# A decoder layer over eight batches on one core: the cross-attention output turned on VectorE in 32x32 blocks, the norms' 1e-5 added on GpSimd, more warm-up matmuls, and new orders on all engines

## The chip, the core and the metric

One NeuronCore of a Trainium2 chip runs the whole kernel. The metric is device time in microseconds, the median of the runs shown.

## What is computed

`x` is 8 x 256 x 128, the context has the same shape. One layer of a decoder: linear self-attention, softmax cross-attention with a causal mask (16 heads of 8), and a routed feed-forward part, each behind a layer norm and each added back to `x`.

```
def _layernorm(x, axis=-1, eps=1e-05):
    m = jnp.mean(x, axis=axis, keepdims=True)
    v = jnp.var(x, axis=axis, keepdims=True)
    return (x - m) / jnp.sqrt(v + eps)
...
        scores = jnp.einsum('bhqd,bhkd->bhqk', q, k) * scale
        scores = jnp.where(causal, scores, -jnp.inf)
        attn = jax.nn.softmax(scores, axis=-1)
        out = jnp.einsum('bhqk,bhkd->bhqd', attn, v)
        out = out.transpose(0, 2, 1, 3).reshape(B, S, H * Dh)
        return out @ Wo.T
...
    x = x + _L0_attn_ref(_layernorm(x, axis=-1), ...)
    x = x + _L0_xattn_ref(_layernorm(x, axis=-1), ctx_1024, ...)
    x = x + _L0_ffn_ref(_layernorm(x, axis=-1), ...)
```

## The kernel before

One step of the program works on one batch of 256 rows (two tiles of 128). Each engine has its own list of steps, written out by hand in the table `ORDER` (a word is step.batch.part), and `program` (L174) calls the steps in that order; within an engine nothing overtakes. Between engines semaphores count finished steps. Eight batches are in flight one behind the other: while batch b is in cross-attention, later batches are in self-attention and earlier ones in the feed-forward part.

The steps that matter here, for one batch:

- Norms 1, 2 and 3 (in front of the three parts). VectorE takes `stats` and `var` (L735): mean and variance, and then, as a third instruction (L747), `vareps` = variance + 1e-5. GpSimd raises it to the power -0.5 in `rstd` (L475), VectorE normalises (`norm`, L763).
- Self-attention: `self_x_t`, `self_q1`, `self_kv`, `self_sum`, `self_out`, `self_o_t`, `self_proj` on TensorE, with copies on ScalarE and `phi`, `kvsum`, `div1`, `x1` on VectorE between them. For batch 0 each is followed by a pair of warm-up matmuls (`keep_warm`, `warm`, L939: identity times identity into `soft_pair`); eleven more stand at the start.
- Scores: q and k are split into three bfloat16 parts, stacked by DMA on SyncE's queue (L363; the third parts of the first batches on GpSimd's). `max` computes the scores in five units into `max_pair`, VectorE takes the row maxima (`reduce`, L832), `maxrow` turns them, two DMAs on each half write them back (`send_max`). Then `soft` computes the scores again in five units into `soft_pair`, shifted by the maxima, and ScalarE exponentiates (`exp`, L641). Both pairs of banks have one copy each: the next unit waits for the reader of the last.
- Values: `pv` multiplies the exponentials by the values into the one bank `pv_bank`, with rows = (pair of heads, value and sum columns) and columns = queries. ScalarE copies the bank out (`outT`, L654), TensorE turns it in four 128x128 transposes (`out_t`, L1115), VectorE divides by the sums in two instructions (`div2`, L850 and L855), TensorE turns the result back in two transposes (`o2_t`, L943), ScalarE copies that (`o2T`, L660), and `o_proj` multiplies by the output weights. VectorE adds the residual (`x2`, L864), which frees `pv_bank` for the next batch.
- Feed-forward: norm 3, `ffn_x_t`, `ffn_router`, two halves of `ffn_gate_up`, `ffn_hid_t`, `ffn_down`, with the choice of experts (`route`, `gate`, `times_up`, `finish`) on VectorE and the convolution, the weighing and the skip sums (`conv`, `hid`, `skip`, `base`) on GpSimd.

The two ends of the turning, before:

```
nc.scalar.copy(outT[b.par][:, :, :].rearrange("p g q -> p (g q)"), bank_of("pv", b)[:, :]).then_inc(outT_done, 1)
...
ins = nc.tensor.transpose(bank_of("pv", b)[:, (2 * t + g) * P:(2 * t + g + 1) * P], outT[b.par][:, g, t * P:(t + 1) * P],
                          ident[:, :])
```

## Time and profile before

| | us |
|---|---|
| median of 3 runs | 179.17 |
| lowest and highest of the runs | 177.8 and 180.55 |
| span of the profiled execution, first to last instruction | 179.1 |

The page gives the busy time of each engine as a share of the span; "PEld" is the loading of weights, which runs beside the matmuls. A busy TensorE is not one at its peak, since the ends of its pipelined matmuls are modelled. An instruction's idle time is put down to the one that released it. The chain is followed back from the last instruction of the kernel. For an fp32 matmul the trace holds two records, for a transpose one.

### The profile page before, as it was taken

To read this page: it belongs to the slowest core of one execution; us is meant where nothing else is said; L and a number is where in the kernel's file an instruction comes from. 1 tells how busy PE (TensorE), PEld (TensorE's weight loads), DVE (VectorE), ACT (ScalarE), POOL (GpSimd) and SP (SyncE) were. 2 spreads that over 40 slices of the span, in tenths; PEclk is the share of its full clock that TensorE was granted. 3 is DMA by queue.
4 is the path that set the end of the run, shared out by engine and by line. 5 is a ranking of instruction groups with operands and counts; after the bars stand their busy time and mean duration, and the time that the engine had idled before them with its cause. 6 is when DMAs were issued, how large, how long until landed. Compare 5 with 4: busy or idle time off the path is not lost.

```text
span 179.1 us, 7215 instructions
## 1 busy us (share of the span) xinstructions
PE 159.0 (89%) x2682; PEld 117.8 (66%) x2682; DVE 141.6 (79%) x464; ACT 126.9 (71%) x283; POOL 87.9 (49%) x171
## 2 busy tenths in 40 slices
PE   6999497887888989999999999999799999998663
PEld 6978365564566766776788667877377668675343
DVE  2335979999976999999899899889878765868831
ACT  7266379673974768977866888847947879974670
POOL 4534667325103411356364275142744475698893
PEclk9999879999999999999999999999999999999999
DMA  5557113220332321320330133122310001010102
GB/s 133 175 207 224 40 48 96 73 60 18 93 76 49 80 66 37 91 63 9 81 91 18 38 76 78 35 62 51 77 37 29 7 6 31 2 33 0 33 0 59
DMA packets 19594, 11.11 MB, mean 62 GB/s; under 512 B 3188, under 2 KB 19188, under 8 KB 19560
## 3 DMA queue, kind: packets, MB, share of 16 engines
q1 hardware_dynamic: 19368, 10.26, 21.7%
q8 instruction: 21, 0.34, 0.9%
...
HBM read 3.10 MB, written 1.05 MB: 23 GB/s over the span
## 4 chain that ended last, share of the span: by engine, by line
PE 62%; ACT 10%; issue 9%; DMA 6%; POOL 4%; DVE 4%; SPq 3%; ACTq 0%; POOLq 0%; DVEq 0%
PE self_bank L939 13%; PE pv_bank L939 12%; PE max_pair L939 8%; PE cross_bank L939 7%; PE soft_pair L939 7%; PE ffn_bank L939 7%; DMA bproj_all<-bproj_dram 4%; ACT probs L641 3%; PE self_bank L943 2%; SPq L363 2%; PE pv_bank L1115 2%; DMA qs<-qparts 1%; ACT hidT L711 1%; ACT vs L634 1%; DVE negmax L832 1%
## 5 line engine op out<-in xcount | busy, mean ns | idle before, releaser
L832 DVE TENSOR_REDUCE negmax<-max_pair 128x4 f32<-128x1024 f32 (+3 forms) x56 | 49.9, 915 | 6.8 <-PE max_pair L939 6.7
L641 ACT ACTIVATE probs<-soft_pair 128x1024 f32<-128x1024 f32 x40 | 41.1, 1027 | 9.8 <-PE soft_pair L939 9.3
L475 POOL TENSOR_TENSOR rstd<-vareps,exponent 128x2 f32<-128x2 f32 x24 | 17.2, 719 | 29.0 <-DVE vareps L747 28.7
L939 PE MATMUL pv_bank<-probs,vs 128*32 128x128 f32 (+3 forms) x512 | 19.0, 301 | 0.2 <-DVE x L864 0.2
L516 POOL TENSOR_TENSOR shared<-shared,tapped 128x256 f32<-128x256 f32 x24 | 17.6, 733 | 2.2 <-ACT tapped L675 1.5
L939 PEld LDWEIGHTS pv_bank<-probs,vs 128*32 128x32 f32 x512 | 13.4, 110 | 5.7 <-issue 1.8
L939 PE MATMUL max_pair<-ks,qs 64*64 64x128 bf16 (+3 forms) x512 | 15.9, 230 | 0.0
L939 PE MATMUL soft_pair<-qs,ks 64*64 64x128 bf16 (+3 forms) x512 | 15.8, 230 | 0.0
L939 PE MATMUL max_pair<-later_key,eye 64*64 64x128 bf16 (+1 forms) x224 | 11.2, 237 | 4.6 <-DMA qs<-qparts 1.4
L939 PEld LDWEIGHTS max_pair<-later_key,eye 64*64 64x64 bf16 x224 | 5.3, 105 | 11.4 <-issue 5.0
L524 POOL TENSOR_TENSOR hid<-hraw,cw 128x256 f32<-128x256 f32 x16 | 9.8, 613 | 5.4 <-DVE hraw L917 4.0
L763 DVE TENSOR_SCALAR xn<-x,mv,rstd 128x128 f32<-128x128 f32 x32 | 11.8, 413 | 0.2
L939 PE MATMUL soft_pair<-earlier_query,eye 64*64 64x128 bf16 (+1 forms) x224 | 11.0, 233 | 0.9 <-ACT probs L641 0.7
L675 ACT ACTIVATE tapped<-x3T,W 128x256 f32<-128x256 f32 x24 | 11.6, 501 | 0.0
L939 PE MATMUL soft_pair<-ident 128*128 128x128 f32 x50 | 9.6, 351 | 1.7 <-POOL ident L400 1.7
L939 PEld LDWEIGHTS max_pair<-ks,qs 64*64 64x64 bf16 x512 | 11.0, 107 | 0.0
L939 PEld LDWEIGHTS soft_pair<-qs,ks 64*64 64x64 bf16 x512 | 11.0, 107 | 0.0
L939 PE MATMUL ffn_bank<-W,x3T 128*128 128x8 f32 (+1 forms) x32 | 10.8, 432 | 0.0
L939 PEld LDWEIGHTS soft_pair<-ident 128*128 128x128 f32 x50 | 9.1, 264 | 1.8 <-POOL ident L400 1.7
L543 POOL TENSOR_TENSOR skip<-skip,x 128x256 f32<-128x256 f32 x8 | 5.8, 728 | 8.9 <-ACT skip L697 8.9
L494 POOL TENSOR_TENSOR kparts<-krest,kparts 128x256 bf16<-128x256 f32 x8 | 5.4, 670 | 9.5 <-ACT kparts L622 9.5
L494 POOL TENSOR_TENSOR qparts<-qrest,qparts 128x256 bf16<-128x256 f32 x8 | 5.4, 673 | 8.6 <-ACT qparts L622 8.6
...
## 6 DMA issues: line engine op xcount, KB each, us to landing
...
qs<-maxparts SPq DMA_DIRECT2D x32, 4.0 KB
...
```

Of the source, the lines that this page charges most:

```text
L363: sp.dma_start(tile[b.third][slot:P:8, :, :], parts[n][b.par][:, part, :]).then_inc(arrived[n][b.third], 16)
L475: nc.gpsimd.tensor_tensor(t["rstd"][b.par][:, :], t["vareps"][:, :], exponent[:, :], ALU.pow).then_inc(rstd_done[n], 1)
L494: nc.gpsimd.tensor_tensor(parts[n][b.par][:, 2, :], rest[n][b.par][:, :], parts[n][b.par][:, 1, :], ALU.subtract).then_inc(lo_done[n], 1)
L516: nc.gpsimd.tensor_tensor(shared[b.par][:, :], shared[b.par][:, :], tapped[b.par][:, j - 1, :], ALU.add).then_inc(shared_done, 1)
L524: nc.gpsimd.tensor_tensor(hid[b.par][:, t, :].rearrange("p (e i) -> p e i", e=EM), hid0[b.par][:, t, :].rearrange("p (e i) -> p e i", e=EM ...
L543: nc.gpsimd.tensor_tensor(skip[b.par][:, :, :], skip[b.par][:, :, :], x2[b.par][:, :, :], ALU.add).then_inc(skip_done, 1)
L641: nc.scalar.activation(probs[b.par][u][:, :, :], soft_pair[:, :].rearrange("p (r x) -> p r x", r=2), ACT.Exp).then_inc(exp_done, 1)
L675: nc.scalar.activation(tapped[b.par][:, i, :], x3T[b.par][:, i + 1:i + 1 + S], ACT.Copy, scale=w["conv"][:, i + 1:i + 2]).then_inc(tapped_ ...
L763: nc.vector.tensor_scalar(t["out"][b.par][:, i, :], source(n, b)[:, i, :], t["mv"][b.par][:, i, 0:1], t["rstd"][b.par][:, i:i + 1], ALU.su ...
L832: nc.vector.tensor_reduce(negmax[:, :, first:first + n, t], of_unit(max_pair, 64 * t + 64, n, at), AX.X, ALU.max, negate=True).then_inc(ma ...
L939: return nc.tensor.matmul(out, lhsT, rhs, start=start, stop=stop, skip_group_check=True)
L943: ins = nc.tensor.transpose(bank[:, i * P:(i + 1) * P], source[:, i, :], ident[:, :])
```

## The change

1. The turning of the cross output. `outT`, `out_t`, `o2_t` and `o2T` are gone, on ScalarE and TensorE. In their place `div2` has four instructions on VectorE: a transpose of all 128 x 512 of `pv_bank` in place, in 32x32 blocks; the reciprocal of the sums and the product as before; and a transpose of the 128 x 256 product in 32x32 blocks into `o2T`, from which `o_proj` multiplies. The rows of the output weights are ordered anew on the host so that blocks suffice.
2. The norms. `vareps` moves from VectorE's `var` into GpSimd's `rstd`, in front of the power, for all 24 norms.
3. Twelve steps `fill` on TensorE, each a pair of warm-up matmuls into `soft_pair`, all in front of the first `soft` unit; they wait for nothing.
4. The lists of all five engines are written anew.

```diff
-            def copy_outT(b, _):
...
-            def copy_o2T(b, _):
...
-            def divide_out2(b, product):
...
+            def divide_out2(b, i):
+
+                blocks = bank_of("pv", b)[:, :].rearrange("p (n c) -> p n c", c=VW)
+                done = 4 * b.c + i
+                if i == 0:
+                    dve.wait_ge(pe_pv, b.count(2, 2))
+                    nc.vector.transpose(bank_of("pv", b)[:, :], bank_of("pv", b)[:, :]).then_inc(o2_steps, 1)
+                    return
+                dve.wait_ge(o2_steps, done)
+                if i == 1:
+                    nc.vector.reciprocal(rden2[:, :, :], blocks[:, :, 16:32:8]).then_inc(o2_steps, 1)
+                elif i == 2:
+                    nc.vector.tensor_tensor(o2[:, :, :].rearrange("p n (u d) -> p n u d", u=2),
+                                            blocks[:, :, 0:16].rearrange("p n (u d) -> p n u d", u=2),
+                                            rden2[:, :, :].unsqueeze(3).to_broadcast([P, H, 2, D]), ALU.mult).then_inc(o2_steps, 1)
                 else:
                     if b.since(2):
-                        dve.wait_ge(pe_o2_t, b.count(1, -1))
...
+                        dve.wait_ge(pe_o, b.count(1, -1))
+                    nc.vector.transpose(o2T[b.par][:, :].rearrange("p (n x) -> p n x", x=32),
+                                        o2[:, :, :].rearrange("p (r n) c -> p n r c", r=2)).then_inc(o2_steps, 1)
...
             def o_proj(b, _):
-                pe.wait_ge(o2T_done, b.count(1, 1))
+                pe.wait_ge(o2_steps, b.count(4, 4))
...
+                    pool.wait_ge(mv_done[n], b.count(2, 2))
+                    if b.since(1):
+                        pool.wait_ge(rstd_done[n], b.count(1))
+                    nc.gpsimd.tensor_scalar(t["vareps"][:, :], t["mv"][b.par][:, :, 1], 1e-5, None, ALU.add).then_inc(vareps_done[n], 1)
...
-                    dve.wait_ge(mv_done[n], b.count(2, 2))
-                    if b.since(1):
-                        dve.wait_ge(rstd_done[n], b.count(1))
-                    nc.vector.tensor_scalar(t["vareps"][:, :], t["mv"][b.par][:, :, 1], 1e-5, None, ALU.add).then_inc(vareps_done[n], 1)
...
+            def fill(_, __):
...
+                warm(WARM_STEP)
...
-        self_x_t.0.0 self_q1.0.0 self_x_t.1.0 self_kv.0.0 self_q1.1.0 cross_k.0.0 self_sum.0.0 self_kv.1.0 self_out.0.0
+        self_x_t.0.0 self_x_t.1.0 self_q1.0.0 self_q1.1.0 self_kv.0.0 self_kv.1.0 cross_k.0.0 self_sum.0.0
```

VectorE where batch 0's output is divided, before (L832 is `reduce`; L850 and L855 are `div2`; L864 is `x2`):

```order
L832 TENSOR_REDUCE negmax<-max_pair 128x2x2
L850 RECIPROCAL rden<-pv_bank 128x32
L855 TENSOR_TENSOR o_0<-pv_bank,rden 128x256
L743 BN_AGGR mv_0<-stats 128x2 x2
L747 TENSOR_SCALAR vareps<-mv_0 128x2
L832 TENSOR_REDUCE negmax<-max_pair 128x2x2 x2
L822 SCALAR_TENSOR_TENSOR krest<-cross_bank,kparts 128x256
L864 TENSOR_TENSOR x_0<-pv_bank,x_0 128x256
```

and now:

```order
L730 BN_STATS stats<-xin 128x6 x2
L826 TENSOR_REDUCE negmax<-max_pair 128x2x2 x2
L793 RECIPROCAL rden<-den 128x32
L798 TENSOR_TENSOR o<-self_bank,rden 128x256
L843 STREAM_TRANSPOSE pv_bank<-pv_bank 128x512
L847 RECIPROCAL rden<-pv_bank 128x32
L849 TENSOR_TENSOR o<-pv_bank,rden 128x256
L855 STREAM_TRANSPOSE o2T<-o 128x256
L826 TENSOR_REDUCE negmax<-max_pair 128x2x2 x2
L863 TENSOR_TENSOR x_0<-pv_bank,x_0 128x256
L741 BN_AGGR mv_1<-stats 128x2 x2
```

(Line numbers of the changed kernel are a few lower.) The two instructions of `div2` have become four in a row, and the next `reduce` stands behind the fourth. `vareps` no longer stands behind `BN_AGGR`.

TensorE behind the last half of the last batch's values (`pv_bank<-probs,vs 32x128`), up to `o_proj` of that batch (`pv_bank<-W,o2T`), before:

```order
L939 MATMUL pv_bank<-probs,vs 32x128 x8
L939 MATMUL ffn_bank<-W,hidT 128x128 x2
L939 MATMUL ffn_bank<-ident,shared 128x128
L939 MATMUL ffn_bank<-W,hidT 128x128 x2
L939 MATMUL ffn_bank<-ident,shared 128x128
L1115 MATMUL pv_bank<-ident,outT 128x128 x4
L943 MATMUL cross_bank<-ident,xn_0 128x128 x2
L939 MATMUL self_bank<-W,x3T 128x512
L939 MATMUL cross_bank<-W,x3T 128x8 x2
L943 MATMUL pv_bank<-ident,o_1 128x128 x2
L939 MATMUL cross_bank<-W,x3T 128x512
L939 MATMUL pv_bank<-W,o2T 128x128 x2
```

and now:

```order
L938 MATMUL pv_bank<-probs,vs 32x128 x8
L938 MATMUL self_bank<-W,x3T 128x512
L938 MATMUL ffn_bank<-W,hidT 128x128 x2
L938 MATMUL ffn_bank<-ident,shared 128x128
L938 MATMUL ffn_bank<-W,hidT 128x128 x2
L938 MATMUL ffn_bank<-ident,shared 128x128
L942 MATMUL cross_bank<-ident,xn_0 128x128 x2
L938 MATMUL pv_bank<-W,o2T 128x128 x2
```

The six transposes of the batch are gone. A half of `ffn_gate_up` of batch 5 comes first; the router and the first half of `ffn_gate_up` of batch 6 (`cross_bank<-W,x3T`) now stand behind `o_proj`.

TensorE in the ramp, batches 0 and 1 in self-attention (`soft_pair<-ident` are the warm-ups; `cross_bank<-ident,xn` is `cross_norm_t` of batch 0), before:

```order
L939 MATMUL self_bank<-kvsum,phiq 128x144 x2
L939 MATMUL soft_pair<-ident 128x128 x2
L939 MATMUL cross_bank<-W,ctxin 64x64 x8
L943 MATMUL self_bank<-ident,o 128x128 x2
L939 MATMUL soft_pair<-ident 128x128 x2
L939 MATMUL ffn_bank<-vones,phik 128x144 x2
L939 MATMUL self_bank<-W,o1T 128x128 x2
L939 MATMUL soft_pair<-ident 128x128 x2
L939 MATMUL ffn_bank<-kvsum,phiq 128x144 x2
L943 MATMUL cross_bank<-ident,xn_0 128x128 x2
```

and now:

```order
L938 MATMUL soft_pair<-ident 128x128 x2
L938 MATMUL ffn_bank<-kvsum,phiq 128x144 x2
L938 MATMUL soft_pair<-ident 128x128 x2
L942 MATMUL self_bank<-ident,o 128x128 x2
L938 MATMUL soft_pair<-ident 128x128 x2
L938 MATMUL self_bank<-W,o1T 128x128 x2
L938 MATMUL soft_pair<-ident 128x128 x4
L942 MATMUL ffn_bank<-ident,o 128x128 x2
L938 MATMUL cross_bank<-W,ctxin 64x64 x8
L938 MATMUL ffn_bank<-W,o1T 128x128 x2
L938 MATMUL soft_pair<-ident 128x128 x4
L942 MATMUL cross_bank<-ident,xn_0 128x128 x2
```

The two batches now go step by step side by side, and the new pairs of warm-ups stand between their steps.

## Rows read from the trace of the kernel before

**Rows 1.** The page: busy time of the engines; the chain that ended last, by engine.

```profile
PE 159.0 (89%) x2682; PEld 117.8 (66%) x2682; DVE 141.6 (79%) x464; ACT 126.9 (71%) x283; POOL 87.9 (49%) x171
...
PE 62%; ACT 10%; issue 9%; DMA 6%; POOL 4%; DVE 4%; SPq 3%; ACTq 0%; POOLq 0%; DVEq 0%
```

**Rows 2.** Windows by stage: stretch in us, busy us of each engine (instructions), clock, DMA.

```profile
0.00:29.40 29.40, 23.90 (x150) 20.42 (x150) 17.25 (x67) 17.86 (x39) 16.28 (x47) 0.94 0.45 133
29.40:55.00 25.60, 20.68 (x375) 14.12 (x378) 22.73 (x59) 17.07 (x39) 7.65 (x18) 1.00 0.26 65
55.00:113.00 58.00, 56.75 (x1224) 42.23 (x1217) 54.06 (x162) 45.55 (x100) 24.84 (x40) 1.00 0.25 60
113.00:141.00 28.00, 26.49 (x590) 19.47 (x589) 23.99 (x79) 20.64 (x45) 11.27 (x20) 1.00 0.19 47
141.00:154.50 13.50, 12.93 (x203) 8.94 (x203) 8.99 (x37) 11.78 (x27) 9.03 (x16) 1.00 0.05 14
154.50:162.20 7.70, 7.66 (x105) 5.57 (x97) 5.12 (x23) 5.92 (x15) 6.34 (x12) 1.00 0.07 19
162.20:179.10 16.90, 10.58 (x60) 7.06 (x60) 9.46 (x42) 8.09 (x22) 12.53 (x22) 1.00 0.09 24
```

**Rows 3.** Groups by form: out<-in, shapes, count; busy us, mean ns; idle before.

```profile
L832 DVE TENSOR_REDUCE negmax<-max_pair 128x4 f32<-128x1024 f32 x16 | 19.5, 1222 | 4.1 <-PE max_pair L939 4.1
...
L939 PE MATMUL soft_pair<-ident 128*128 128x128 f32 x50 | 9.6, 351 | 1.7 <-POOL ident L400 1.7
...
L1115 PE MATMUL pv_bank<-ident,outT 128*128 128x128 f32 x32 | 4.9, 276 | 0.0
...
L747 DVE TENSOR_SCALAR vareps<-mv 128x2 f32<-128x2 f32 x24 | 4.8, 199 | 1.0 <-DVE mv L743 0.2
...
L654 ACT COPY outT<-pv_bank 128x512 f32<-128x512 f32 x8 | 4.7, 586 | 6.5 <-PE pv_bank L939 6.4
...
L855 DVE TENSOR_TENSOR o<-pv_bank,rden 128x256 f32<-128x256 f32 x8 | 3.3, 417 | 0.1
...
L943 PE MATMUL pv_bank<-ident,o 128*128 128x128 f32 x16 | 3.2, 284 | 0.0
...
L660 ACT COPY o2T<-pv_bank 128x256 f32<-128x256 f32 x8 | 3.0, 373 | 1.1 <-PE pv_bank L943 1.0
...
L850 DVE RECIPROCAL rden<-pv_bank 128x32 f32<-128x32 f32 x8 | 2.8, 350 | 0.1
...
L532 POOL TENSOR_SCALAR sig<-tanr 128x16 f32<-128x16 f32 x8 | 1.6, 205 | 9.7 <-ACT tanr L683 9.4
```

**Rows 4.** Windows of single microseconds in the ramp.

```profile
20.00:21.00 1.00, 0.10 (x1) 0.13 (x2) 0.86 (x5) 0.00 (x0) 0.80 (x2) 1.00 0.00 0
...
22.00:23.00 1.00, 1.00 (x5) 0.71 (x4) 0.72 (x6) 0.37 (x1) 0.01 (x1) 0.50 0.00 0
```

**Rows 5.** Chain of waits, 122 to 130 us: start, us, what.

```profile
122.06 0.64 PE cross_bank L939 x2
...
126.87 2.50 DMA qs<-qparts
...
129.94 0.47 PE max_pair L939 x12
```

**Rows 6.** Chain of waits behind the last batch's values.

```profile
156.92 1.53 PE ffn_bank L939 x12
...
160.59 1.12 PE cross_bank L939 x2
161.71 0.45 PE pv_bank L939 x4
```

**Rows 7.** Timeline: two normalisations of VectorE (L763), one with GpSimd at work.

```profile
65.71 0.60 DVE L763 TENSOR_SCALAR xn<-x,mv,rstd 128x128 f32<-128x128 f32 x2
...
148.87 1.19 POOL L524 TENSOR_TENSOR hid<-hraw,cw 128x256 f32<-128x256 f32 x2
148.89 1.24 DVE L763 TENSOR_SCALAR xn<-x,mv,rstd 128x128 f32<-128x128 f32 x2
```

More of the change, by code:

```diff
@@ new lines @@
+        o_proj.0.0 soft.1.2 max.2.4 soft.1.3 self_x_t.5.0 cross_v.4.0 soft.1.4 maxrow.2.0 ffn_x_t.0.0
+        self_q1.5.0 max.3.0 pv.1.0 max.3.1 cross_norm_t.4.0 ffn_router.0.0 self_kv.5.0 max.3.2 cross_q2.4.0
+        ffn_gate_up.0.0 max.3.3 soft.2.0 self_sum.5.0 pv.1.1 soft.2.1 cross_k.5.0 self_out.5.0 max.3.4 soft.2.2
+        ffn_gate_up.0.1 self_o_t.5.0 soft.2.3 o_proj.1.0 maxrow.3.0 self_proj.5.0 cross_v.5.0 soft.2.4 max.4.0
+        pv.2.0 max.4.1 pv.2.1 cross_norm_t.5.0 ffn_hid_t.0.0 self_x_t.6.0 max.4.2 soft.3.0 cross_q2.5.0
@@ new lines @@
+        self_q1.6.0 max.4.3 soft.3.1 self_kv.6.0 ffn_down.0.0 max.4.4 soft.3.2 self_sum.6.0 ffn_x_t.1.0
+        cross_k.6.0 self_out.6.0 ffn_router.1.0 o_proj.2.0 maxrow.4.0 ffn_gate_up.1.0 self_o_t.6.0 soft.3.3
+        cross_v.6.0 self_proj.6.0 soft.3.4 max.5.0 pv.3.0 self_x_t.7.0 max.5.1 cross_norm_t.6.0 self_q1.7.0
+        cross_q2.6.0 pv.3.1 soft.4.0 max.5.2 cross_k.7.0 self_kv.7.0 max.5.3 soft.4.1 ffn_gate_up.1.1
+        cross_v.7.0 max.5.4 soft.4.2 o_proj.3.0 self_sum.7.0 ffn_hid_t.1.0 maxrow.5.0 self_out.7.0 soft.4.3
@@ new lines @@
+        max.6.0 ffn_down.1.0 self_o_t.7.0 max.6.1 soft.4.4 self_proj.7.0 max.6.2 soft.5.0 pv.4.0 pv.4.1
+        ffn_x_t.2.0 ffn_x_t.3.0 soft.5.1 max.6.3 cross_norm_t.7.0 ffn_router.2.0 ffn_router.3.0 cross_q2.7.0
+        soft.5.2 ffn_gate_up.2.0 soft.5.3 max.6.4 o_proj.4.0 ffn_gate_up.2.1 ffn_gate_up.3.0 maxrow.6.0 pv.5.0
+        soft.5.4 max.7.0 ffn_gate_up.3.1 max.7.1 soft.6.0 pv.5.1 ffn_hid_t.2.0 soft.6.1 max.7.2 ffn_down.2.0
+        soft.6.2 max.7.3 o_proj.5.0 ffn_x_t.4.0 soft.6.3 max.7.4 ffn_router.4.0 soft.6.4 maxrow.7.0
@@ L145 @@
+        ffn_gate_up.4.0 pv.6.0 pv.6.1 ffn_hid_t.3.0 ffn_gate_up.4.1 soft.7.0 ffn_down.3.0 soft.7.1 o_proj.6.0
+        ffn_x_t.5.0 soft.7.2 ffn_router.5.0 ffn_hid_t.4.0 soft.7.3 ffn_gate_up.5.0 soft.7.4 pv.7.0 pv.7.1
+        ffn_gate_up.5.1 ffn_down.4.0 ffn_x_t.6.0 o_proj.7.0 ffn_router.6.0 ffn_hid_t.5.0 ffn_gate_up.6.0
+        ffn_down.5.0 ffn_x_t.7.0 ffn_gate_up.6.1 ffn_router.7.0 ffn_gate_up.7.0 ffn_hid_t.6.0 ffn_gate_up.7.1
+        ffn_down.6.0 ffn_hid_t.7.0 ffn_down.7.0
     """,
@@ L247, in build @@
         probs = [[sb(f"probs{i}{u}", [P, 2, 512]) for u in range(SOFT_N)] for i in range(2)]
-        outT = two("outT", [P, 2, S])
         rden2 = sb("rden2", [P, H, 2])
-        o2, o2T = two("o2_", [P, T, C]), two("o2T", [C, S])
+        o2, o2T = sb("o2", [P, H, 2 * D]), two("o2T", [C, S])
         x2 = two("x2_", [P, T, C])
```

221 lines of the change are left out of this document (90 added, 131 removed).

## Prediction

> **What bounds the kernel now.** I read the page first [rows 1]: TensorE is busy for 159.0 us of a span of 179.1 and holds 62% of the chain, VectorE for 141.6. Neither average decides. So I cut the span into stages and asked for the busy time of each engine in each [rows 2]. The cuts are where `max` of batch 0 begins (29.4), where `pv` of batch 0 begins (55), two cuts in the later batches (113, 141), the beginning and the last `x2` of `pv` of batch 7 (154.5, 162.2).
>
> - 0 to 29.4: a ramp. No engine is full (TensorE 23.9 of 29.4, VectorE 17.25); batch 0 goes through its steps one after the other.
> - 29.4 to 55: VectorE 22.73 of 25.6 (89%), TensorE 20.68.
> - 55 to 113: TensorE 56.75 of 58 (98%) and VectorE 54.06 (93%): both near full, each waiting for the other's scores.
> - 113 to 141: TensorE 26.49 of 28, VectorE 23.99. The chain has a hole here [rows 5]: q of batch 7 is made at 122.06, goes through SyncE's queue, lands after a transfer of 2.50, and `max` starts at 129.94.
> - 141 to 154.5: TensorE 12.93 and ScalarE 11.78 of 13.5; VectorE only 8.99.
> - From 154.5: a tail on batches 5 to 7; behind 162.2 TensorE is busy for 10.58 of 16.9.
>
> Of the profiled execution only the span, 179.1, is recorded; it lies 0.07 under the median of 179.17, so a sum made against the span is a sum against the median.
>
> **What the turning costs.** Per batch TensorE loses (4.9 + 3.2)/8 = 1.01 us of transposes and ScalarE (4.7 + 3.0)/8 = 0.96 of copies [rows 3]. VectorE keeps the reciprocal (0.35) and the product (0.42) and gains two block transposes, which the trace does not show. The nearest rows are its other passes: 128x1024 in 1222 ns, 128x256 in 417 [rows 3], so 1.05 ns for each further column. At that rate 128x512 takes 417 + 256 x 1.05 = 0.69 and 128x256 takes 0.42: 1.11 a batch. Below, I bound the two by the cost of an instruction with hardly any data, 0.2 each (`vareps`) [rows 3]: 0.40. Above, by twice the rate: 1.22 (the row of 1024 columns) and 0.84, that is 2.06. I take 1.11, since a block transpose reads and writes each column once like the other passes. `vareps` gives back 4.8/8 = 0.60, so VectorE goes up by 0.5 a batch.
>
> The Trainium skill ("VectorE: DVE Perf Modes", The three transpose paths) gives 311 ns for a 128x128 bf16 block transpose on VectorE against 390 on TensorE, and its Rules for kernel authors send a 128x128 transpose to TensorE. In the trace TensorE takes 4.9/32 = 0.15 us of its time for one [rows 3], far less than the page's 390. An estimate from the page, four times 311, puts the first turning at 1.24 in place of 0.69, and would make my sum about 178.3 (0.55 more a batch, by the slope of the second rival).
>
> **The norms.** 24 additions go to GpSimd. Its nearest row is 0.205 (`sig`, 128x16) [rows 3]. In the chain of a norm this replaces 0.20 on VectorE, plus a second wait on its own queue; the path is 0 to 0.2 longer for each norm. In stages 2 and 3 VectorE has other steps between `var` and `norm`, so nothing waits; on the tail one norm is bare. The price of the other kind is a VectorE instruction that stands while GpSimd works: a pair of normalisations takes 0.60 alone and 1.24 beside a GpSimd pass [rows 7]. At worst each addition holds VectorE for its own 0.2: 4.8 in all. I take nothing, since an addition of two columns is far from the 1.19 of work in that row, and keep 4.8 as a rival.
>
> **The warm-ups.** 50 records, 25 matmuls, take 9.6 [rows 3]; 24 more take 9.2 at that rate, all before the first `soft` unit. TensorE's idle time in the first two stages is 5.5 + 4.9 = 10.4 [rows 2], so they fit only where it waits. In exchange TensorE need not fall to half clock: TensorE is busy for only 0.10 us of the microsecond from 20 to 21, and from 22 to 23 the granted clock is 0.50, the level of 1.2 GHz [rows 4].
>
> **The sum, by stage, against 179.1.**
> 1. Ramp: 0. Batches 0 and 1 now go side by side, so each step of batch 0 waits for its twin and for pairs of warm-ups; against that stands the stretch at half clock. Range -1.5 to +2.
> 2. 29.4 to 55: -0.5. VectorE is fullest and loses some five `vareps` of 0.2; warm-ups can take half of this back or more. Range -1.5 to +1.5.
> 3. 55 to 113, four batches: VectorE needs 54.06 + 2.0 = 56.1, TensorE 56.75 - 4.0 = 52.7. At VectorE's old share of 93% the stage would take 60.2 (+2.2); at TensorE's old share of 98% taken over by VectorE, 57.2 (-0.8). I take 0, a share of 97%: VectorE waited mainly for scores, and TensorE now has room. Range -1 to +2.2.
> 4. 113 to 141, two batches: TensorE holds the chain, 2 x 1.01 = -2.0; in the new list the q of batch 7 has one more `pv` and a `soft` between it and its `max`, which fills a part of the hole, -0.3. VectorE rises to 25.0 of 25.7, so this is about all. Range -4 to 0.
> 5. 141 to 154.5: TensorE and ScalarE each lose one batch's share: -1.0. Range -1.7 to 0.
> 6. `pv` of batch 7 to its `x2`: now `o_proj` starts 161.71 - 156.92 = 4.79 behind the end of `pv`, which the row at 156.92 follows at once [rows 6]. Then: on VectorE 0.69 + 0.35 + 0.42 + 0.42 and a `gate` of 0.42 that stands between, 2.3; on TensorE in the new list one `ffn_gate_up` (1.12), `ffn_down` (1.53) and two transposes (0.4), 3.05. The later one counts: -1.8. Range -2.6 to 0.
> 7. The tail: the router and half `ffn_gate_up` that stood in front of `o_proj` come behind it. TensorE has 6.3 idle there, so the wait for norm 3 covers most; with the longer norm I take +0.6. Range 0 to +2.2.
>
> Sum: 0 - 0.5 + 0 - 2.3 - 1.0 - 1.8 + 0.6 = -5.0: **174.1 us**.
>
> **The rivals.**
> - VectorE takes over as the bound and returns the gain: stage 3 at +2.2, stages 4 and 5 at half (-1.6), the rest as above: -1.1, 178.0. For it speaks the 93%; against it that TensorE stands at 98% in the same stage. Chance 0.22.
> - Slower than before: a block transpose costs twice per column, 2.06 a batch. VectorE then rises by 1.46 a batch: stage 3 needs 60.0, at 97% 61.8 (+3.8); stage 4 needs 26.9 of 28 and gains nothing; stage 5 -0.5; stage 6 is 3.25 on VectorE with 0.4 of waits between its dependent steps, -1.1; the rest as above: +2.3, 181.4. From 1.11 (-5.0) to 2.06 (+2.3) the sum rises by 7.7 for each microsecond, so it decides from 1.76 a batch on. No row speaks for it but none shows the operation. Chance 0.10.
> - The added GpSimd work stalls VectorE. Of 24 additions 16 lie where VectorE is nearly full: 16 x 0.2 = +3.2, 177.3. For it speaks row 148.89 [rows 7], against it that the passes from PSUM cost on average what their columns cost (1222 ns for 1024) [rows 3]. Chance 0.08. The Trainium skill ("GPSIMD Engine Reference", Specifications) says that GpSimd shares SBUF interfaces with VectorE and contends with some of its instructions; by that the rival is possible, and the pair at 148.89 agrees.
> - The new lists gain more: ramp -1, the hole of stage 4 gone (-4.0), stage 3 at -0.8, the rest as above: -8.5, 170.6. Chance 0.12.
> - The forecast: 0.48, with a range of its own from 171.5 to 176.5.
>
> **How the numbers follow.** Two per cent, about what a measurement of this kernel tells from no change, is 175.6 and 182.8. Faster: 0.42 of the forecast's 0.48, all 0.12 of the fourth rival, 0.05 of the others: 0.59. Slower: a third of the second rival and 0.02 for lists that fit badly, 0.05. The rest, 0.36, is within. The range runs from the fourth rival, a little under, to the other side of the first: 169.5 to 180.5.
>
> **What would show it.** In the profile after: STREAM_TRANSPOSE of 128x512 at 0.6 to 0.8 and of 128x256 at 0.4; VectorE's busy time up by about 4 (141.6 to 145.7), ScalarE's down by 7.7; in 55 to 113 VectorE at 96% or more; no second at clock 0.50 in the ramp; `max` of batch 7 not behind a transfer; `o_proj` of batch 7 some 3 us behind the end of `pv`. I am wrong if the transposes take over 1.76 a batch, if `max` of batch 0 starts behind 31, or if VectorE's share in stage 3 stays at 93%.

## The result

Ten executions of the kernel after, in two measurements, have a median of 176.2 us (175.7 to 177.1). Beside runs of the kernel before on the same chip the ratio is 0.985 (95% interval 0.981 to 0.990) in the first measurement and 0.981 (0.976 to 0.986) in a second one: 1.5 to 1.9% faster. Predicted were 174.1 us with a range of 169.5 to 180.5: the time lies in the range, but 2.1 us above the number, and the gain is about half to two thirds of the 2.8% that the number claimed. An execution that is more than 1.5% longer than the fastest of its kernel counts in the medians below but not in the ratios; so 15 of 73 executions of the kernel before stay out (without them its median is 179.6), and none of the ten of the kernel after.

Span for span the sum looks better: the profiled execution of before has a span of 179.1, the one of after 174.0, 5.1 us less against the 5.0 predicted. The experiments show why both sentences are true, and that the agreement of the second is partly luck.

The page of the kernel after: busy time of each engine (share of the span) with its instructions, then the chain that ended last, by engine.

```profile
PE 159.1 (91%) x2682; PEld 117.9 (68%) x2682; DVE 145.6 (84%) x456; ACT 121.9 (70%) x267; POOL 93.2 (54%) x195
...
PE 41%; DVE 27%; issue 18%; POOL 5%; ACT 4%; DMA 1%; SPq 1%; DVEq 0%; POOLq 0%; ACTq 0%
```

Against [rows 1] VectorE gained 4.0 us of work and ScalarE lost 5.0 (forecast 4.1 and 7.7). VectorE's part of the chain rose from 4% to 27% and TensorE's fell from 62% to 41%: two engines now hold it by turns.

The windows of the kernel after with the borders of [rows 2], the last two stages together: busy us of TensorE, its weight loads, VectorE, ScalarE and GpSimd, then the granted clock, the DMA share and GB/s (the last row reaches 6 us beyond the end of the span).

```profile
0.00:29.40 29.40, 26.86 (x200) 23.60 (x201) 17.24 (x68) 20.17 (x42) 17.63 (x55) 1.00 0.49 140
29.40:55.00 25.60, 23.00 (x432) 16.66 (x430) 24.15 (x57) 17.17 (x39) 8.60 (x16) 1.00 0.25 60
55.00:113.00 58.00, 56.30 (x1191) 41.40 (x1183) 54.89 (x162) 41.76 (x91) 27.89 (x55) 1.00 0.25 61
113.00:141.00 28.00, 26.59 (x578) 18.08 (x578) 25.91 (x87) 22.03 (x46) 13.22 (x25) 1.00 0.14 33
141.00:154.50 13.50, 13.16 (x230) 8.84 (x221) 11.08 (x41) 10.76 (x23) 10.62 (x20) 1.00 0.12 33
154.50:180.00 25.50, 13.22 (x80) 9.35 (x78) 12.34 (x47) 9.97 (x28) 15.20 (x27) 0.95 0.08 22
```

The ramp ran at clock 0.94 in [rows 2] and has 1.00 now. From 55 to 113 TensorE is at 97% and VectorE at 94.6% (93% before).

The groups of the kernel after, different shapes apart, that answer to [rows 3]: busy us, mean ns of one | idle before.

```profile
L826 DVE TENSOR_REDUCE negmax<-max_pair 128x4 f32<-128x1024 f32 x16 | 19.4, 1216 | 1.9 <-PE max_pair L938 1.7
...
L757 DVE TENSOR_SCALAR xn<-x,mv,rstd 128x128 f32<-128x128 f32 x32 | 10.8, 379 | 0.5 <-POOL rstd L485 0.5
...
L843 DVE STREAM_TRANSPOSE pv_bank<-pv_bank 128x512 f32<-128x512 f32 x8 | 5.8, 721 | 0.4 <-PE pv_bank L938 0.2
...
L855 DVE STREAM_TRANSPOSE o2T<-o 128x256 f32<-128x256 f32 x8 | 3.5, 440 | 0.1
...
L481 POOL TENSOR_SCALAR vareps<-mv 128x2 f32<-128x2 f32 x24 | 5.6, 234 | 19.8 <-DVE mv L741 18.8 <-POOL rstd L485 0.5
```

The two turns take 0.72 and 0.44 us, 1.16 a batch (forecast 0.69, 0.42, 1.11); an addition on GpSimd 0.234 (0.205); VectorE's normalisations did not slow on average (379 ns; 413 in the kernel before).

The two single microseconds of [rows 4] in the kernel after:

```profile
20.00:21.00 1.00, 1.00 (x10) 0.94 (x8) 0.90 (x4) 0.73 (x2) 0.39 (x1) 1.00 0.00 0
22.00:23.00 1.00, 0.97 (x7) 0.90 (x6) 0.97 (x7) 0.60 (x2) 0.98 (x2) 1.00 0.03 8
```

TensorE is busy for 1.00 where it was for 0.10, and the clock stays at its upper level.

The timeline of TensorE in the kernel after behind the values of batch 7, which answers to [rows 6]: start, us, instruction, and in brackets what it waited for.

```profile
150.58 2.38 PE L938 MATMUL pv_bank<-probs,vs 128*32 128x256 f32 x64
152.89 1.12 PE L938 MATMUL self_bank<-W,x3T 128*128 128x512 f32 x2
...
155.84 0.71 PE L938 MATMUL pv_bank<-W,o2T 128*128 128x128 f32 x4 [0.27 <-DVE o2T L855]
```

`o_proj` of batch 7 starts 2.95 us behind the end of `pv` (the row at 152.89 follows it at once); forecast 3.05, before 4.79.

### The profile page after: what moved, and what is told of

It is laid out like the page before. It is cut to its first block, busy times and chain, and to the rows that moved or that the text cites. A ratio compares the mean times of both kernels' runs of the same rounds, so it can differ in the third digit from the quotient of the medians.

```text
span 174.0 us, 7196 instructions
## 1 busy us (share of the span) xinstructions
PE 159.1 (91%) x2682; PEld 117.9 (68%) x2682; DVE 145.6 (84%) x456; ACT 121.9 (70%) x267; POOL 93.2 (54%) x195
## 3 DMA queue, kind: packets, MB, share of 16 engines
HBM read 3.10 MB, written 1.05 MB: 24 GB/s over the span
## 4 chain that ended last, share of the span: by engine, by line
PE 41%; DVE 27%; issue 18%; POOL 5%; ACT 4%; DMA 1%; SPq 1%; DVEq 0%; POOLq 0%; ACTq 0%
PE soft_pair L938 10%; PE self_bank L938 10%; DVE negmax L826 7%; PE max_pair L938 5%; PE pv_bank L938 5%; PE ffn_bank L938 4%; PE cross_bank L938 3%; DVE stats L730 2%; DVE gated L909 2%; POOL shared L526 2%; DVE xn L757 2%; PE self_bank L942 2%; DMA qs<-maxparts 1%; DVE pv_bank L843 1%; DVE picked L886 1%
## 5 line engine op out<-in xcount | busy, mean ns | idle before, releaser
L938 PE MATMUL pv_bank<-probs,vs 128*32 128x128 f32 (+3 forms) x512 | 19.9, 301 | 0.0
L526 POOL TENSOR_TENSOR shared<-shared,tapped 128x256 f32<-128x256 f32 x24 | 17.6, 735 | 1.9
L938 PE MATMUL soft_pair<-ident 128*128 128x128 f32 x98 | 16.2, 310 | 1.7 <-POOL ident L406 1.7
L938 PEld LDWEIGHTS soft_pair<-ident 128*128 128x128 f32 x98 | 14.9, 223 | 2.0 <-POOL ident L406 1.7
L481 POOL TENSOR_SCALAR vareps<-mv 128x2 f32<-128x2 f32 x24 | 5.6, 234 | 19.8 <-DVE mv L741 18.8
L938 PE MATMUL max_pair<-later_key,eye 64*64 64x128 bf16 (+1 forms) x224 | 11.2, 237 | 2.1 <-DVE negmax L826 1.0
L757 DVE TENSOR_SCALAR xn<-x,mv,rstd 128x128 f32<-128x128 f32 x32 | 10.8, 379 | 0.5 <-POOL rstd L485 0.5
L673 ACT ACTIVATE tapped<-x3T,W 128x256 f32<-128x256 f32 x24 | 11.0, 501 | 0.0
L938 PEld LDWEIGHTS soft_pair<-earlier_query,eye 64*64 64x64 bf16 x224 | 5.2, 105 | 8.3 <-ACT probs L651 4.3
```

The source lines that it names most:

```text
L481: nc.gpsimd.tensor_scalar(t["vareps"][:, :], t["mv"][b.par][:, :, 1], 1e-5, None, ALU.add).then_inc(vareps_done[n], 1)
L526: nc.gpsimd.tensor_tensor(shared[b.par][:, :], shared[b.par][:, :], tapped[b.par][:, j - 1, :], ALU.add).then_inc(shared_done, 1)
L673: nc.scalar.activation(tapped[b.par][:, i, :], x3T[b.par][:, i + 1:i + 1 + S], ACT.Copy, scale=w["conv"][:, i + 1:i + 2]).then_inc(tapped_ ...
L757: nc.vector.tensor_scalar(t["out"][b.par][:, i, :], source(n, b)[:, i, :], t["mv"][b.par][:, i, 0:1], t["rstd"][b.par][:, i:i + 1], ALU.su ...
L938: return nc.tensor.matmul(out, lhsT, rhs, start=start, stop=stop, skip_group_check=True)
```

## The experiments

All times are medians; the ratio is to runs of the kernel before on the same chip, with its 95% interval. The last columns cut the span of the profiled execution at the first and the last transposition of the row maxima (`maxrow` of batches 0 and 7), read off the timeline of TensorE. What each label stands for is said below, where its edit is shown.

| kernel | us | ratio | to maxrow 0 | to maxrow 7 | rest |
|---|---|---|---|---|---|
| before, [rows 1] | | | 40.7 | 100.3 | 38.1 |
| before, again (e0_before) | 179.35 | 1.000 (0.996 to 1.004) | 40.3 | 98.7 | 38.1 |
| after | 176.28 | 0.985 (0.981 to 0.990) | 38.4 | 99.9 | 35.7 |
| after, again (a_after) | 176.23 | 0.981 (0.976 to 0.986) | 38.0 | 100.8 | 35.7 |
| e1_no_fill | 177.03 | 0.985 (0.980 to 0.989) | 40.0 | 100.0 | 35.7 |
| e2_before_fill | 182.21 | 1.013 (1.007 to 1.018) | 39.7 | 102.4 | 38.1 |
| e3_turn_old | 187.75 | 1.041 (1.035 to 1.047) | 40.6 | 105.4 | 40.9 |
| e4_var_dve | 180.56 | 1.008 (1.004 to 1.013) | 38.8 | 103.8 | 35.8 |
| e5_turn_adds_old | 186.50 | 1.038 (1.029 to 1.047) | 41.0 | 104.4 | 40.4 |
| s1_dve | 183.99 | 1.023 (1.014 to 1.031) | 38.7 | 108.3 | 36.8 |
| s2_pe | 183.72 | 1.023 (1.016 to 1.029) | 38.0 | 107.4 | 36.2 |
| p1_relief_old | 180.22 | 0.999 (0.995 to 1.004) | 40.7 | 100.8 | 37.5 |
| p2_after_noturn | 175.51 | 0.975 (0.972 to 0.977) | 37.9 | 100.2 | 35.5 |
| s3_act | 176.30 | 0.978 (0.975 to 0.981) | 38.0 | 100.6 | 35.7 |
| v1_norm1_act | 178.05 | 0.988 (0.985 to 0.991) | 38.3 | 102.2 | 36.0 |
| v2_nomask | 175.50 | 0.973 (0.967 to 0.980) | 38.4 | 100.1 | 35.7 |
| v2_nomask_old | 182.69 | 1.012 (1.004 to 1.020) | 40.9 | 101.2 | 38.2 |
| p3_relief_pv_first | 182.05 | 1.013 (1.006 to 1.019) | 41.9 | 101.8 | 37.5 |
| b_both_new | 174.20 | 0.970 (0.964 to 0.975) | 38.3 | 99.0 | 35.6 |
| l_sp_new | 193.59 | 1.075 (1.068 to 1.083) | 40.6 | 112.0 | 39.1 |

### How a time stands to a span

No edit: the kernel before once more.

> The kernel before, unchanged, to learn how its time stands to its span and why its executions differ. Theory 1 (the forecast's sum was right against the profiled execution, its base was wrong): a time lies 2.0 to 2.1 us over its span, as in the four executions of the kernel after, so the median of about 179.5 goes with a span of about 177.5, and the profiled one of 179.1 was long by 1.5 us. Theory 2 (the clock makes the difference): executions with a mean granted clock of 0.99 have spans of 178.5 or more, those with 1.00 spans of 177 or less. Rival: the time lies 0 to 0.1 us over the span here, and the spread has nothing to do with the clock.

In 73 executions of the kernel before that have both numbers, the time lies 1.71 to 2.14 us over the span, 1.95 on average; in ten of after 1.8 to 2.1. The median time is 180.0, the median span 178.0, and 61 of the 73 spans are shorter than the profiled 179.1. Theory 1 holds. Theory 2 holds in part: the mean time is 178.7 for the 18 executions whose mean granted clock rounds to 1.00, 179.9 for 37 at 0.99, 181.1 for 14 at 0.98 and 182.7 for 4 at 0.97, but the groups overlap (176.3 to 179.5 us of span at 0.99), so the clock is not all.

The profiled execution of this run (span 177.2) shows another part. The chain at the place of [rows 5]: start, us, what.

```profile
121.12 0.63 PE cross_bank L939 x2
...
127.16 0.46 PE soft_pair L939 x20
127.62 0.40 issue
128.01 0.47 PE max_pair L939 x12
128.48 2.31 PE pv_bank L939 x64
```

Here `max` of batch 7 follows `soft` with 0.40 us between. In [rows 5] it waited for a transfer of q and began at 129.94. The hole that the forecast counted on as a property of the kernel stood in that execution and not in this one.

### The parts, one by one

The block transposes alone, in the old lists (VectorE's and TensorE's at batch 0; so in each batch, `outT` and `o2T` are gone from ScalarE's; `div2` as in the kernel after):

```diff
-        div1.4.2 rest_q.3.0 reduce.2.1 div2.0.0
-        div2.0.1 var1.6.0 reduce.2.2
+        div1.4.2 rest_q.3.0 reduce.2.1 div2.0.0 div2.0.1
+        div2.0.2 div2.0.3 var1.6.0 reduce.2.2
...
-        out_t.0.0 cross_k.4.0 max.2.2 soft.1.1 o2_t.0.0
+        cross_k.4.0 max.2.2 soft.1.1
```

> The kernel before with the block transposes alone: the cross output turned on VectorE, TensorE's six transposes and ScalarE's two copies gone, old lists, no warm-ups, the 1e-5 still added on VectorE. VectorE gains 1.11 us of work a batch, TensorE and ScalarE lose 1.01 and 0.97. The forecast's steps: the end of the program gains 1.8 us behind the last pv, the middle about 2.3 less what VectorE's 1.1 us cost: 176 to 178. If VectorE bounds the middle (7.7 us for each us a batch, with 0.60 us not given back): 180 or more.

187.75, 4.1% slower than before by the ratio, some 7.4 us: in the range of the second theory (180 or more), far from the first. The timeline of VectorE in this kernel, in the middle:

```profile
92.73 0.36 DVE L809 SCALAR_TENSOR_TENSOR qrest<-cross_bank,qparts 128x256 f32<-128x256 f32 x1
93.01 0.59 DVE L750 TENSOR_SCALAR xn<-x,mv,rstd 128x128 f32<-128x128 f32 x2
93.52 0.41 DVE L842 TENSOR_TENSOR o<-pv_bank,rden 128x256 f32<-128x256 f32 x1
93.97 0.45 DVE L848 STREAM_TRANSPOSE o2T<-o 128x256 f32<-128x256 f32 x1
94.33 0.54 DVE L766 SCALAR_TENSOR_TENSOR phik<-expk,reluk 128x256 f32<-128x256 f32 x1
94.80 1.28 DVE L819 TENSOR_REDUCE negmax<-max_pair 128x4 f32<-128x768 f32 x2
```

No gap in this stretch: each row starts about as the one before ends, and no bracket names a releaser. TensorE waits for VectorE: the view of waits has, for TensorE's weight loads in this kernel and then in the kernel before (e0_before), us in total, times, longest us:

```profile
PEld max_pair L931 <- DVE negmax L819: 8.5, 16, 1.4
```

```profile
PEld max_pair L939 <- DVE negmax L832: 4.2, 10, 1.4
```

So in the old lists TensorE waits twice as long for the row maxima. That it is VectorE's load that makes it wait is not shown: from 55 to 113 VectorE is busy for 54.13 of 58 us here, as in [rows 2] (54.06), and the next kernel speaks against it. The executions of this kernel also have mean clocks of 0.96 to 0.99, so a part of the 7.4 may be the clock.

The transposes and the additions on GpSimd, in the old lists without warm-ups (the edit above, and `vareps` in GpSimd's `rstd` as in the kernel after):

> The block transposes and the additions on GpSimd in the lists of the kernel before, without warm-ups: everything but the new lists. The turns alone took 187.8. If VectorE's load is what costs there, taking 0.60 us a batch off it gives back 4 to 5 us: 183 to 184, still slower than before, and the new lists are worth 6 us or more. If it was the lists' clash with the turns and not VectorE's load: within 1.5 us of 187.8. If the GpSimd additions were as good as the forecast's step: under 180.

186.5: taking the additions off gives back 1.2 us there by the medians and 0.3% by the ratios, which is not clear of noise; 4 to 5 us were expected if VectorE's load were the cause. VectorE's busy time fell by 5.4 (150.9 to 145.5), and TensorE's weight loads still wait 8.4 us, 17 times, for the row maxima. That is the second theory's case: the old lists clash with the turns, whatever VectorE's load. In the new lists the additions are worth more, as the kernel after with the additions back on VectorE shows:

```diff
- nc.gpsimd.tensor_scalar(t["vareps"][:, :], t["mv"][b.par][:, :, 1], 1e-5, None, ALU.add).then_inc(vareps_done[n], 1)
+ nc.vector.tensor_scalar(t["vareps"][:, :], t["mv"][b.par][:, :, 1], 1e-5, None, ALU.add).then_inc(vareps_done[n], 1)
```

> The kernel after with the additions of 1e-5 back on VectorE; lists, turns and warm-ups stay. VectorE gets back 24 instructions, 0.60 us a batch. If VectorE bounds the middle of the program (7.7 us of time for each us a batch, the slope of the forecast's second rival): 4 to 5 us slower than the kernel after, 180 to 181. If TensorE bounds it: no more than 1 us slower, under 177.5. Between them: each engine bounds a part of the batches.

180.56, 4.3 us slower than the kernel after, as the first theory had it; VectorE's busy time went up by 4.0 (145.6 to 149.6). Without the move of the additions the whole change is 0.8% slower than before (ratio 1.008).

The warm-ups, taken from TensorE's list of the kernel after, and put into that of the kernel before (some of the twelve places):

```diff
-        self_sum.1.0 self_out.0.0 self_out.1.0 fill.0.6 self_o_t.0.0 self_proj.0.0 fill.0.0 self_o_t.1.0
+        self_sum.1.0 self_out.0.0 self_out.1.0 self_o_t.0.0 self_proj.0.0 self_o_t.1.0
```

> The kernel after without its twelve pairs of warm-up matmuls; all else stays. If the 2.3 us that the first row maxima came earlier are due to the clock that stays up, the clock falls to 0.50 around 20 to 25 us and the time rises by 1.3 to 2.3 us over the kernel after (to about 178). The forecast's own step counted nothing for the stage up to the first score: then no change within 0.5 us. Third possibility: the pairs delay other work; then it becomes faster by up to 0.5 us.

```diff
-        self_out.1.0 cross_norm_t.0.0 self_x_t.2.0
+        fill.0.0 self_out.1.0 fill.0.6 fill.0.7 fill.0.3 cross_norm_t.0.0 fill.0.2 fill.0.8 self_x_t.2.0
```

> The kernel before with the twelve pairs of warm-up matmuls alone, put behind the same steps of TensorE's list as in the kernel after (three of them ahead of the first cross_norm_t). If the clock is what the ramp gained: granted clock 1.00 throughout, first row maxima about 2 us earlier than at 40.73, and 1 to 2 us less than the kernel before; executions that differ less among themselves. If it is the new lists: no change within 0.5 us, or slower by up to 1 us as the 9.2 us of warm-ups stand in the way.

Without them the kernel after takes 177.03, 0.8 us more, between the first two theories; the ratios (0.985 each in the first measurement) do not tell the two kernels apart. Three of its six executions kept a clock of 1.00 and took 176.2 to 176.5, as long as the kernel after; the other three, at 0.98 and 0.99, took 177.6 to 178.9. The profiled one has the fall, in windows of one microsecond:

```profile
20.00:21.00 1.00, 0.17 (x2) 0.00 (x0) 0.90 (x5) 0.80 (x2) 0.32 (x1) 0.72 0.00 0
21.00:22.00 1.00, 0.93 (x4) 0.82 (x4) 1.00 (x7) 0.72 (x2) 0.66 (x2) 0.50 0.00 0
```

So the warm-ups cost nothing where the clock would have stayed up, and save 1.4 us or more where it would have fallen. In the kernel before they cost 2.2 us, which no theory had, though four of six executions kept a clock of 0.998 or more (the other two 0.99): there `max` waits 3.6 us for the parts of k (the view of waits); in e0_before no wait for them is listed.

By this ladder, in ratios, the change is made of: turns +4.1%, additions -0.3%, new lists -5.3% (186.5 to 177.0, 9.5 us), warm-ups 0 to -0.4%. The shares hang on the order in which the parts are put in: the additions come to 0.3% in the old lists and 2.3% in the new ones. With nothing at all in place of the turning (p1_relief_old and p2_after_noturn, below), new lists, additions and warm-ups together are worth 4.7 us. So the turns need the new lists, and no single part carries the gain; the new lists with the old turning were not run. One list can't be changed alone: each engine waits for steps that the others' lists have in another order. Only SyncE's was exchanged.

```diff
-        lo_k.6.0 send_max.5.0 store_out.0.0 mid_k.7.0
+        lo_q.5.0 mid_q.5.0 store_out.0.0 send_max.4.0 mid_k.6.0
```

> The kernel of e5_turn_adds_old (turns and additions in the old lists, 186.5) with the new list on SP's queue alone; the other four can't be exchanged singly, since each waits for steps that the others have in another order. If the order of the transfers is what the new lists bring: 178 to 183. If the new lists gain by the order of TensorE's and VectorE's work: within 1.5 us of 186.5.

193.6, 7 us slower than with the old list: two theories missed. TensorE stands there four times for transfers of q, k and the row maxima, 2.9, 1.5, 1.1 and 1.1 us, 6.6 in all; in e5_turn_adds_old no such wait is listed. SyncE's waits for a result that it is to store are not the difference in sum: 30.0 us here (four, up to 15.1), 40.3 there (six, up to 9.7). The new order of the queue does not fit the other old lists. Which of the other four lists carries the gain was not separated.

### Load put on, load taken off

Onto the kernel after, in batches 0 to 6: two more block transposes a batch for VectorE, six matmuls a batch for TensorE, a copy a batch for ScalarE.

```diff
+ for spare_out in spare if b.c < 7 else []:                                       # s1_dve, ahead of the first turn
+     nc.vector.transpose(spare_out[:, :], bank_of("pv", b)[:, :])
+ for i in range(6 if b.c < 7 else 0):                                             # s2_pe, ahead of o_proj
+     mm(bank_of("pv", b)[:, i % 4 * P:(i % 4 + 1) * P], ident[:, :], ident[:, :])
+ if b.c < 7:                                                                      # s3_act, ahead of the copy of x3T
+     nc.scalar.copy(spare[b.par][:, :], w_gate_up)
```

> The kernel after with each batch's first 128x512 block transpose done two more times in batches 0 to 6, into buffers that nobody reads: VectorE gets 1.44 us a batch more, 10.1 us in all. If VectorE bounds the middle: 8 to 10 us slower than the kernel after (184 to 186). If TensorE bounds it: under 3 us slower. The forecast put VectorE's share of the stage from 55 to 113 at 96% and TensorE's at 97%, which would give a loss near 9 us.

> The kernel after with six warm-up matmuls into the pv bank ahead of o_proj in batches 0 to 6, as many as the transposes that the change took from TensorE there: about 1.0 us a batch more on TensorE, 7 us in all, and nothing on VectorE. If TensorE bounds the middle: 6 to 7 us slower than the kernel after (182 to 183). If VectorE bounds it: under 2.5 us slower, since TensorE's 1.0 us fits into the time in which it waits for VectorE.

> The kernel after with one more 128x512 copy a batch on ScalarE in batches 0 to 6, ahead of the copy of x3T, some 0.6 us each, 4.2 us in all: about two thirds of what the change took from ScalarE there. If ScalarE stands beside the bound, as the forecast had it: under 1 us slower. If the three engines hand to each other so tightly that any load counts: 2 to 4 us slower.

VectorE: its busy time rose by 8.2 (145.6 to 153.8; 10.1 were expected), the time by 7.8. TensorE: by 8.2 (159.1 to 167.3) and 7.5. ScalarE: nothing, as forecast. The four executions of s1_dve lie between 183.2 (clock 1.00) and 185.7 (0.98), so some of its 7.8 goes with the clock. The two pairs of theories took it that one engine bounds the middle; load on either costs nearly all of itself. A rival to that reading is the place: both loads stand between `pv` and the residual that frees `pv_bank`, and the other engine waits for them (TensorE's weight loads 3.3 us for `o2T` in s1_dve, 0.5 in the kernel after; VectorE 4.3 us for `o_proj` in s2_pe, 0.5 in the kernel after), while ScalarE's copies stand elsewhere. In e4_var_dve the load lies in the norms and costs as much (4.3 for 4.0), so for VectorE it is not that place alone; for TensorE and ScalarE no run separates place and load.

The other direction: the transposes and copies of before taken out with nothing in their place (`div2` writes its product where `o_proj` reads it), and the same in the kernel after.

```diff
-                    nc.vector.transpose(bank_of("pv", b)[:, :], bank_of("pv", b)[:, :]).then_inc(o2_steps, 1)
...
-                    nc.vector.tensor_tensor(o2[:, :, :].rearrange("p n (u d) -> p n u d", u=2),
+                    nc.vector.tensor_tensor(o2T[b.par][:, :].rearrange("p (n u d) -> p n u d", u=2, d=D),
...
-                    nc.vector.transpose(o2T[b.par][:, :].rearrange("p (n x) -> p n x", x=32),
-                                        o2[:, :, :].rearrange("p (r n) c -> p n r c", r=2)).then_inc(o2_steps, 1)
```

> The kernel before, in its own lists, with TensorE's six transposes and ScalarE's two copies a batch taken away and nothing put in their place on VectorE: both turns are left out, so the cross-attention output is not the reference's. TensorE loses 1.01 us a batch and ScalarE 0.97, VectorE has what it had. By the forecast's steps (middle -2.3, end -1.8): 175 to 176. If VectorE is a bound of the old lists as much as TensorE: the middle gives 1 us or less, the end 1.8 to 2.4, so 176.5 to 177.5. If the old lists hold the gain back whatever the engines do: over 178.5.

> The kernel after, in its own lists, without the two block transposes of each batch (the cross-attention output is then not the reference's): VectorE loses 1.16 us a batch, 9.3 us in all. If VectorE's load is a bound downwards as it was upwards (7.7 us for 10.1 us added): 169 to 171. If TensorE, at 97% in the stage from 55 to 113, takes over at once: 173 to 175. The forecast costed the turns at nothing outside the last batch's 0.6: then 175.5 or more.

p1_relief_old: 180.2, nothing gained, though TensorE's busy time fell by 4.5 (159.0 to 154.5): the third theory's range. The chain of this kernel at batch 7: start, us, what (SPq is an issue on SyncE's queue).

```profile
122.89 0.64 PE cross_bank L926 x2
...
123.56 0.39 ACT qparts L613
...
126.52 1.24 SPq L362
...
127.86 1.98 DMA qs<-qparts
129.85 0.56 issue
130.41 0.47 PE max_pair L926 x12
```

From q to `max` lie a copy, six issues one after the other from 123.97 to 127.76, and 1.98 to land: 6.9 us in which TensorE's list has less to do than before. And the tail: `o_proj` of batch 7 starts 6.58 behind the start of `pv` instead of 7.01, because the old list has FFN steps between them.

p2_after_noturn: 175.5, 0.7 us under the kernel after. VectorE's busy time fell by 6.1 (145.6 to 139.5). So the turns cost the new lists 0.7 at most, near the noise. The forecast took nothing for them, in the middle (a share of 97%) as in the tail (2.3 on VectorE beside 3.05 on TensorE; its 0.6 there is for the FFN steps and the norm), and that was nearly right, in the new lists.

A larger load off TensorE, with the output unchanged: the scores that only give the row maxima go without their mask.

```diff
- mask_diagonals(lambda r, c: scores[64 * c:64 * c + 64, r, :, 64 * t:wide], later_key, n, at == 0)
...
-                                         start=False)
+                                         start=fresh and j == 0)
```

> The kernel after without the causal mask in the scores that only give the row maxima (the 224 matmuls max_pair<-later_key; a maximum over a few more scores is as good a shift for the softmax, whose own mask stays, so the output is the reference's): TensorE loses 11.2 us, 1.40 a batch, nobody else loses or gains. If TensorE bounds the kernel after downwards as it did upwards (7.4 us for some 7 added): 166 to 169. If VectorE, at 95% in the stage from 55 to 113, takes over after what its waits leave, 3 to 5 us: 171 to 173.5. If a list holds back what is taken out of it, as the old lists did: 175 or more.

> The kernel before without the same 224 matmuls, in its own lists: TensorE loses 1.40 us a batch. If the old lists hold back any relief of TensorE, as with the six transposes (no change): 178.5 or more. If what held the six transposes back was the place (behind pv, where o_proj waits for VectorE) and not the list: 171 to 175.

In the new lists 0.7 us gained, which is not clear of noise; in the old ones 1.2% lost against before (0.4 to 2.0%), some 2.2 us. A kernel with 224 matmuls fewer is slower. Its row for the first maxima of batch 7 on TensorE:

```profile
129.86 0.46 PE L939 MATMUL max_pair<-ks,qs 64*64 64x256 bf16 x8 [2.16 <-DMA qs<-qparts]
```

TensorE comes to the transfer sooner and stands for 2.16 us; behind that gap the granted clock is 0.52 from 130 to 132 and 0.62 from 132 to 134, where from 113 to 141 it was 1.00 in [rows 2]. All four executions have a mean clock of 0.97 or 0.98, and executions of before at 0.98 take 1.1 us more than their median: a part of the 2.2 goes with the clock that falls behind this gap. TensorE's busy time fell by 3.1 us in the new lists (159.1 to 156.0), so the 11.2 of the expectation was no measure of the load.

To see whether that transfer is what ate the relief in p1_relief_old, `pv.3.0` was put ahead of `max.5.0` and `pv.5.0` ahead of `max.7.0`:

```diff
-        self_o_t.6.0 max.5.0 soft.3.4 self_proj.6.0 cross_v.6.0 max.5.1 pv.3.0 pv.3.1
+        self_o_t.6.0 pv.3.0 max.5.0 soft.3.4 self_proj.6.0 cross_v.6.0 max.5.1 pv.3.1
...
-        soft.5.4 max.7.0 pv.5.0 pv.5.1
+        soft.5.4 pv.5.0 max.7.0 pv.5.1
```

> The kernel of p1_relief_old (old lists, the six transposes and two copies left out and no turn in their place, so the output is not the reference's) with the first part of pv of batches 3 and 5 moved on TensorE ahead of the first maxima of batches 5 and 7, as the new lists have it for batch 5: TensorE has 1.8 us of work while the parts of q and k are still on their way. If the transfers are what ate the relief there: 1 to 2.5 us faster than p1_relief_old, 177.5 to 179. If VectorE holds these stages as well: within 0.7 us of 180.2.

182.05, 1.8 us slower: the expectation missed. VectorE now waits 8.8 us for the maxima's scores (7.5 in p1_relief_old, 5.2 in e0_before) and TensorE's `pv` 1.5 for ScalarE's exponentials. That the transfers ate the relief is not shown; other waits of nearly the same length stand beside them.

Both busiest engines relieved at once (the edits of p2_after_noturn and v2_nomask together):

> The kernel after without the block transposes and without the mask in the maxima's scores together (the output is not the reference's): VectorE loses 9.3 us and TensorE 11.2, each of which alone gave 0.8. If TensorE and VectorE hold each other up, so that only relief of both counts: 167 to 171. If the order of the lists and the transfers hold the batches, whatever the engines' loads: 174 to 175.5.

And VectorE relieved by way of ScalarE:

```diff
+ nc.scalar.activation(t["out"][b.par][:, i, :], source(n, b)[:, i, :], ACT.Identity,
+                      bias=t["nbias"][b.par][:, i:i + 1], scale=t["rstd"][b.par][:, i:i + 1]).then_inc(xn_done[n], 1)
```

> The kernel after with the first norm's two normalising instructions of batches 4 to 7 moved from VectorE to ScalarE (GpSimd works out the negative mean times the reciprocal deviation). VectorE loses 4 times 0.58, 2.3 us; ScalarE gains as much, GpSimd about 4 times 0.45. By the slope of 0.76 us for each us on VectorE: 1.8 us faster than the kernel after, 174.5. If ScalarE's load counts as much as VectorE's: no change within 0.5 us. If ScalarE waits there for GpSimd in its list's order: slower by up to 2 us.

b_both_new: 174.2, 2.0 us under the kernel after; VectorE's busy time is 6.8 us less (138.8) and TensorE's 3.9 (155.2). That lies in the second theory's range, by which the order of the lists and the transfers hold the batches; the run does not show which of the two. v1_norm1_act: 178.05, 1.8 slower. A normalisation takes 485 ns on ScalarE and 342 on VectorE, and TensorE then waits 2.1 us for ScalarE's exponentials (0.6 in the kernel after). It is no test of relief alone: VectorE's busy time fell by only 0.7 (145.6 to 144.9), ScalarE's rose by 3.0 and GpSimd's by 2.0.

v2_nomask has the reference's output and the lowest ratio of the kernels that do, 0.973 (0.967 to 0.980); its interval overlaps those of the kernel after, so it is not shown to beat it.

## Why the prediction missed

**Two steps failed: the base of the sum, and TensorE's relief in the middle (steps 4 and 5).** Of the base the text says: "it lies 0.07 under the median of 179.17, so a sum made against the span is a sum against the median." It is not: a time lies 1.95 us over its span, so the profiled execution stands for a time of about 181.1, among the longest of this kernel, while the median is 179.6 to 180.0, by the two ways of counting above. 181.1 less 5.0 would have been 176.1. Of the 2.1 us of the miss, 0.4 to 0.9 are this base, and the rest is a gain of 3.4 to 3.8 between the medians in place of 5.0. The likeliest part of that loss is the wait for q in [rows 5]: TensorE stood 1.4 us for that transfer in the profiled execution and not at all in e0_before.

That the spans differ by 5.1, as the sum has it, is luck: from e0_before (177.2) to the second profile of the kernel after (174.5) it is 2.7, and the largest part, the middle, has not the cause that the sum gives it.

**Steps 1 and 2, to the start of `pv` of batch 0** (-0.5): 55.25 before, 55.07 after, 0.2 less; between the second profiles (e0_before, a_after) 54.38 and 54.64, 0.3 more. But the row maxima of batch 0 come 2.3 us earlier and the new lists put `pv` later; the forecast saw none of this inside. The warm-ups do what the text says they might, and in the median give 0.8 at most, where the step took 0.

**Steps 3 to 5, from there to `pv` of batch 7** (0 - 2.3 - 1.0 = -3.3): 99.29 before, 95.51 after, 3.8 less against the profiled execution, 2.7 against e0_before (98.21), and only 1.8 from there to a_after (96.39). The size is near in one pair of profiles; the reason was wrong: "TensorE holds the chain, 2 x 1.01" and the 1.0 of step 5 priced the relief at the full busy time, but in p1_relief_old this relief alone gives nothing, and in the new lists a further 3.1 us off TensorE (v2_nomask) gives 0.7 at most. In its place the runs show that the gain needs the new lists and the move of the additions together. VectorE's share from 55 to 113 was to be 96% or more, and a share of 93% a sign of being wrong; it is 94.6% in one execution and 93.5% in a_after (54.21 of 58).

**The rival that VectorE takes over** had a chance of 0.22 and a time of 178.0. In the old lists the turns cost more than it allows (e3_turn_old, +7.4), but e5_turn_adds_old speaks against VectorE's load as the reason. The forecast gave the new lists 0.3 us in the middle; with the turns in place they are worth 9.5.

**Steps 6 and 7**: -1.8 + 0.6. `o_proj` of batch 7 is at 2.95 behind `pv` (3.05 forecast); from its start to the end of the span 18.2 us against 17.6 in e0_before, +0.6. Both sizes hold, step 6 in part by luck: it had TensorE's own steps (3.05) end last, but they take 2.68, and `o_proj` then stands 0.27 us for VectorE's second turn. And p1_relief_old shows that the gain comes from the new list as well: without it, 0.4 of the 1.8 (`o_proj` 6.58 behind the start of `pv` in place of 7.01).

What stays open is which steps of the new lists gain the 9.5 us, in which of the four engines' lists, and what they would give with the old turning.
